# Image 0's first sums on VectorE in 512-column blocks, and GpSimd's x sums in 512-column blocks

### What is the reference?

```python
# x: (16, 1024, 32, 32), fp32; Wt, Wp, Wg: (512, 1024); Wz: (1024, 512)
t = einsum('oc,bchw->bohw', Wt, x)
p = einsum('oc,bchw->bohw', Wp, x)
g = einsum('oc,bchw->bohw', Wg, x)
# for each image, over all of its n = 512*1024 values, three orders o = 0, 1, 2:
att[o] = sum_n(alpha[o] * p**o * g)
y      = sum_o(att[o] * alpha[o] * t**o)
z = einsum('oc,bchw->bohw', Wz, y)
out = layer_norm_per_image(z) * gn_w + gn_b + x
```

### What does the change do?

In image 0 the eight first x sums move from GpSimd to VectorE, and with them the S3 sums. The weight sums are no longer written over the raw quarters, but into the places where their own low halves go later, so that the split of a sum works in place. All sums are taken block by block (512 columns) and no longer in pairs of blocks, and the order in which the weight operands of image 0 are split is another. In the images after the first, GpSimd's sums are the same ones, in 16 operations of 512 columns instead of 8 of 1024.

```diff
-A_ORDER = (0, 5, 1, 2, 3, 6, 4)
+A_ORDER = (0, 1, 2, 3, 5, 4, 6)
...
+        s1_raw, s3_raw = (sums_a[:, 8 * j + KB:8 * j + KX, :] for j in (4, 3))
+        s2_raw, s4_raw = sums_b[:, 0:KB, :], sums_b[:, KB:KX, :]
...
 # ScalarE, image 0
                         if j == 0:
-                            for c, landed in ((0, a22_early), (2, a22_landed)):
-                                act.wait_ge(landed, 16)
-                                a_split(a22_raw, 5, (c, c + 1))
-                                act.wait_ge(a_summed, c + 2)
-                                a_split(s2_raw, 1, (c, c + 1))
-                                for k in (c, c + 1):
-                                    b_split(b, 1, k)
+                            for k in range(KB):
+                                b_split(b, 1, k)
+                                act.wait_ge(a_summed, k + 1)
+                                a_split(s2_raw, 1, (k,))
...
 # VectorE
-            def a_sum(dst, in0, in1, c, op):
-                nc.vector.tensor_tensor(dst[:, c:c + 2, :], in0[:, c:c + 2, :], in1[:, c:c + 2, :],
-                                        op).then_inc(a_summed, 1)
+            def a_sum(dst, in0, in1, k, op, done=None):
+                nc.vector.tensor_tensor(dst[:, k, :], in0[:, k, :], in1[:, k, :], op).then_inc(done or a_summed, 1)
+
+            def first_b_sum(dst, in0, in1, k):
+                d, i0, i1 = (flat_t[:, 4 * buf + k, :] for buf in (dst, in0, in1))
+                nc.vector.tensor_tensor(d, i0, i1, ALU.subtract).then_inc(b_summed, 1)
...
 # VectorE, image 0
                         if j == 0:
-                            for c, landed in ((0, a21_early), (2, a21_landed)):
-                                a_split(a22_raw, 5, (c, c + 1))
-                                dve.wait_ge(landed, 16)
-                                dve.wait_ge(a_lo_ready, KB + 2 * c + 2)
-                                a_sum(a22_raw, a21_raw, a22_raw, c, ALU.add)
-                                dve.wait_ge(a_summed, c + 1)
-                                a_sum(s2_raw, a22_raw, a11_raw, c, ALU.subtract)
-                                a_split(s2_raw, 1, (c, c + 1))
-                                for k in (c, c + 1):
-                                    b_split(b, 1, k)
+                            for k in range(KB):
+                                dve.wait_ge(b12_early if k < 2 else b_landed[R12], 16)
+                                dve.wait_ge(b_lo_ready, k + 1)
+                                first_b_sum(R11, R12, R11, k)
+                                dve.wait_ge(b22_early if k < 2 else b_landed[R22], 16)
+                                dve.wait_ge(b_summed, 2 * k + 1)
+                                first_b_sum(RT, R22, R11, k)
+                                dve.wait_ge(a22_early if k < 2 else a22_landed, 16)
+                                dve.wait_ge(a21_early if k < 2 else a21_landed, 16)
+                                a_sum(s1_raw, a21_raw, a22_raw, k, ALU.add, s1_summed)
+                                dve.wait_ge(s1_summed, k + 1)
+                                a_sum(s2_raw, s1_raw, a11_raw, k, ALU.subtract)
+                                b_split(b, 1, k)
+                                a_split(s2_raw, 1, (k,))
+                            for k in range(KB):
+                                a_sum(s3_raw, a11_raw, a21_raw, k, ALU.subtract)
...
                         elif j == 2:
-                            a_split(a21_raw, 3)
-                            a_split(a12_raw, 6)
+                            a_split(s3_raw, 3)
                         elif j == 3:
-                            a_split(a22_raw, 4)
+                            a_split(a22_raw, 5)
+                            a_split(s1_raw, 4)
...
+                    if isinstance(b, int) and b == 0 and j == 1:
+                        for k in range(KB):
+                            a_sum(s4_raw, a12_raw, s2_raw, k, ALU.subtract)
+                    elif isinstance(b, int) and b == 0 and j == 3:
+                        a_split(s4_raw, 6)
...
 # GpSimd
-            def b_sum(dst, in0, in1, c, op):
-                d, i0, i1 = (flat_t[:, 4 * buf + 2 * c:4 * buf + 2 * c + 2, :] for buf in (dst, in0, in1))
+            def b_sum(dst, in0, in1, k, op):
+                d, i0, i1 = (flat_t[:, 4 * buf + k, :] for buf in (dst, in0, in1))
                 nc.gpsimd.tensor_tensor(d, i0, i1, op).then_inc(b_summed, 1)
 
             def b_sums(b):
...
+                if isinstance(b, int):
+                    pool.wait_ge(b_lo_ready, KB * 3)
+                else:
+                    for k in range(KB):
                         pool.wait_ge(b_landed[R12], 16 * b + 16)
-                    pool.wait_ge(b_lo_ready, KB * STAGES * b + 2 * c + 2)
-                    b_sum(R11, R12, R11, c, ALU.subtract)
...
+                        pool.wait_ge(b_lo_ready, KB * STAGES * b + k + 1)
+                        b_sum(R11, R12, R11, k, ALU.subtract)
                         pool.wait_ge(b_landed[R22], 16 * b + 16)
-                    pool.wait_ge(b_summed, 8 * b + 2 * c + 1)
-                    b_sum(RT, R22, R11, c, ALU.subtract)
-                if isinstance(b, int):
-                    for c in (0, 2):
-                        pool.wait_ge(a_summed, c + 1)
-                        nc.gpsimd.tensor_tensor(a21_raw[:, c:c + 2, :], a11_raw[:, c:c + 2, :],
-                                                a21_raw[:, c:c + 2, :], ALU.subtract).then_inc(s3_ready, 1)
-                for c in range(2):
-                    pool.wait_ge(b_summed, 8 * b + 4)
-                    b_sum(R12, R22, R12, c, ALU.subtract)
-                for c in range(2):
+                        pool.wait_ge(b_summed, 16 * b + 2 * k + 1)
+                        b_sum(RT, R22, R11, k, ALU.subtract)
+                for k in range(KB):
+                    pool.wait_ge(b_summed, 16 * b + 8)
+                    b_sum(R12, R22, R12, k, ALU.subtract)
+                for k in range(KB):
                     pool.wait_ge(b_landed[R21], 16 * b + 16)
-                    pool.wait_ge(b_lo_ready, KB * (STAGES * b + 1) + 2 * c + 2)
-                    b_sum(RT, R21, RT, c, ALU.subtract)
+                    pool.wait_ge(b_lo_ready, KB * (STAGES * b + 1) + k + 1)
+                    b_sum(RT, R21, RT, k, ALU.subtract)
```

More of the change, by code:

```diff
@@ L92, in rbf_nonlocal_block @@
         with ExitStack() as phase1:
+            with nc.sbuf_tensor("sums_a", [P, 48, HALF], FP32) as sums_a:
+                pass
             split_a = phase1.enter_context(nc.sbuf_tensor("split_a", [P, 48, HALF], FP32R))
-            with nc.sbuf_tensor("s2_raw", [P, KB, HALF], FP32) as s2_raw:
+            with nc.sbuf_tensor("sums_b", [P, 2 * KB, HALF], FP32) as sums_b:
                 pass
@@ L170, in rbf_nonlocal_block @@
         a_summed = sem("a_summed")
-        s3_ready = sem("s3_ready")
+        s1_summed = sem("s1_summed")
         b_hi_ready = sem("b_hi_ready")
@@ L233, in load_b @@
                 done = 4 * STAGES * (b - 1)
-                sp.wait_ge(b_summed, 8 * (b - 1) + 8)
+                sp.wait_ge(b_summed, 16 * (b - 1) + 16)
                 sp.wait_ge(b_lo_ready, done + 4 * 2 + 4)
@@ L363, in stage @@
                 for k in range(KB):
-                    if isinstance(b, int) and b == 0 and j == 1:
-                        pe.wait_ge(a_lo_ready, KB + 2 * (k - k % 2) + 2 + k % 2 + 1)
-                    elif isinstance(b, int) and b == 0:
+                    if isinstance(b, int) and b == 0:
                         pe.wait_ge(a_lo_ready, KB * A_ORDER.index(j) + k + 1)
@@ L521, in b_split @@
                 elif j == 1:
-                    act.wait_ge(b_summed, 8 * b + 2 * (k // 2) + 2)
+                    act.wait_ge(b_summed, 16 * b + 2 * k + 2)
                 elif j == 3:
-                    act.wait_ge(b_summed, 8 * b + 5 + k // 2)
+                    act.wait_ge(b_summed, 16 * b + 8 + k + 1)
                 elif j == 4:
-                    act.wait_ge(b_summed, 8 * b + 2 * (k // 2) + 1)
+                    act.wait_ge(b_summed, 16 * b + 2 * k + 1)
                 else:
-                    act.wait_ge(b_summed, 8 * b + 7 + k // 2)
+                    act.wait_ge(b_summed, 16 * b + 12 + k + 1)
                 if not (isinstance(b, int) and b == 0 and j == 0):
@@ L539, in copy_p1 @@
                 if isinstance(b, int) and b == 0:
-                    act.wait_ge(a_summed, 4)
-                    act.wait_ge(s3_ready, 2)
+                    act.wait_ge(a_summed, 2 * KB)
                 else:
@@ L549, in copy_g @@
                 if isinstance(b, int) and b == 0:
-                    act.wait_ge(a_lo_ready, STAGES * KB)
+                    act.wait_ge(a_lo_ready, KB * A_ORDER.index(5) + KB)
                 else:
@@ L573, in pg_image @@
                         elif j == 2:
-                            act.wait_ge(s3_ready, 2)
-                            a_split(a21_raw, 3)
```

(58 more changed lines are left out.)

### Where does the old version spend its time?

One profiled execution on the slowest core, in us unless ns is written; L12 is line 12 of the kernel. 1 busy time (PEld: TensorE's weight loads), 2 busy tenths in 40 slices (PEclk: granted clock), 3 DMA queues, 4 the chain that ended last, 5 costly groups with the idle time before them and its releaser, 6 DMA issues.

```text
span 2650.8 us, 33913 instructions
## 1 busy us (share of the span) xinstructions
PE 2551.4 (96%) x11202; PEld 2098.8 (79%) x11202; DVE 1961.9 (74%) x2789; ACT 875.2 (33%) x1295; POOL 553.6 (21%) x274
## 2 busy tenths in 40 slices
PE   6999999999999999999999999999999999999995
PEld 5787777778777778777888888887888888888884
DVE  8766677776677776667867788777777777877778
ACT  4222222222222222222434333443334433344333
POOL 4321233331133332123011110111001110111103
PEclk8999999999999999999999999999999999999998
DMA  4111111111111111111425443553335434354334
GB/s 149 46 61 64 48 63 47 47 47 63 63 47 59 39 44 63 63 48 48 143 80 191 147 138 115 175 183 134 138 128 183 175 128 136 136 190 169 133 140 162
DMA packets 111385, 280.56 MB, mean 106 GB/s; under 512 B 7840, under 2 KB 7840, under 8 KB 111264
## 3 DMA queue, kind: packets, MB, share of 16 engines
q1 hardware_dynamic: 93984, 216.04, 24.3%
q10 hardware_dynamic: 17280, 62.92, 6.0%
HBM read 211.82 MB, written 67.11 MB: 105 GB/s over the span
## 4 chain that ended last, share of the span: by engine, by line
PE 75%; DVE 12%; issue 8%; ACT 3%; ACTq 0%; DVEq 0%; POOL 0%; POOLq 0%
PE bank_b L355 13%; PE bank_a L355 13%; PE bank_a L357 12%; PE bank_a L356 12%; PE bank_b L357 12%; PE bank_b L356 12%; DVE flat_t L808 3%; DVE split_b L790 3%; DVE x_lo L907 2%; DVE flat_t L796 2%; ACT x_hi L611 1%; DVE fin L1006 1%; ACT fin L671 1%; ACT y_hi L651 0%; ACT split_b L535 0%
## 5 line engine op out<-in xcount | busy, mean ns | idle before, releaser
L790 DVE TENSOR_TENSOR split_b<-flat_t,split_b 128x512 fp32r<-128x512 f32 x448 | 441.8, 992 | 348.2 <-ACT split_b L535 348.2
L535 ACT CAST split_b<-flat_t 128x512 fp32r<-128x512 f32 x448 | 278.7, 623 | 900.4 <-PE bank_a L357 426.7
L1184 POOL TENSOR_TENSOR flat_t<-flat_t 128x1024 f32<-128x1024 f32 x128 | 349.2, 2738 | 863.7 <-DVE split_b L790 859.6
L355 PE MATMUL bank_b<-split_b,split_a 128*128 128x512 f32 x768 | 301.6, 393 | 29.7 <-DVE split_b L790 29.6
L355 PE MATMUL bank_a<-split_b,split_a 128*128 128x512 f32 x768 | 300.6, 391 | 21.4 <-DVE split_b L790 21.4
L356 PE MATMUL bank_b<-split_b,split_a 128*128 128x512 f32 x768 | 300.5, 391 | 0.0
L357 PE MATMUL bank_b<-split_b,split_a 128*128 128x512 f32 x768 | 300.2, 391 | 0.0
L356 PE MATMUL bank_a<-split_b,split_a 128*128 128x512 f32 x768 | 299.4, 390 | 0.0
L357 PE MATMUL bank_a<-split_b,split_a 128*128 128x512 f32 x768 | 299.3, 390 | 0.0
L907 DVE TENSOR_TENSOR x_lo<-x_raw,x_hi 128x1024 fp32r<-128x1024 f32 x128 | 216.2, 1689 | 95.7 <-ACT x_hi L611 95.6
L611 ACT CAST x_hi<-x_raw 128x1024 fp32r<-128x1024 f32 x128 | 134.9, 1054 | 339.7 <-PE bank_a L357 180.8
(11 more groups left out here) (119 smaller groups left out, 4767.8 us busy)
## 6 DMA issues: line engine op xcount, KB each, us to landing
x_raw<-in_x_dram SPq DMA_DIRECT2D x132, 512.0 KB, 3.8
flat_t<-in_x_dram SPq DMA_DIRECT2D x61, 1024.0 KB, 4.9
fin<-in_x_dram SPq DMA_DIRECT2D x120, 512.0 KB, 5.2
out_dram<-fin ACTq DMA_DIRECT2D x116, 512.0 KB, 3.7
flat_t<-in_x_dram SPq DMA_DIRECT2D x4, 512.0 KB, 9.3
flat_t<-in_wpg_t_dram SPq DMA_DIRECT2D x4, 512.0 KB, 10.1
z_sb<-in_wt_t_dram SPq DMA_DIRECT2D x4, 512.0 KB, 5.3
z_sb<-in_wz_t_dram SPq DMA_DIRECT2D x4, 512.0 KB, 6.4
```

The source lines that it names most:

```text
L355: nc.tensor.matmul(bank, hi_w, hi_x, start=first, stop=False, skip_group_check=resumed)
L535: nc.scalar.copy(b_hi[:, k, :], flat_t[:, 4 * B_FROM[j] + k, :]).then_inc(b_hi_ready, 1)
L790: nc.vector.tensor_tensor(b_lo[:, k, :], flat_t[:, 4 * B_FROM[j] + k, :], b_hi[:, k, :].bitcast(FP32), ALU.subtract).then_inc(b_lo_ready, 1)
L1184: nc.gpsimd.tensor_tensor(d, i0, i1, op).then_inc(b_summed, 1)
```

### How fast was the old version?

| what | value |
|---|---|
| time, median of 3 runs | 2655.45 us (2654.43 to 2655.7) |
| the profiled execution | 2652.6 us, its span 2650.8 us |
| TensorE busy | 2551.4 us (96%) |
| VectorE busy | 1961.9 us (74%) |
| ScalarE busy | 875.2 us (33%) |
| GpSimd busy | 553.6 us (21%) |
| TensorE busy in 0 to 10, 10 to 20, 20 to 30, 30 to 40, 40 to 50, 50 to 60 us | 4.38, 8.31, 1.12, 6.41, 8.39, 10.00 us |
| granted TensorE clock in the same stretches (1.00 is full) | 1.00, 1.00, 0.63, 0.84, 0.68, 1.00 |
| GpSimd's x sums (line 1184), 128x1024 | 128, mean 2738 ns |
| VectorE's split of one 128x512 block of x while GpSimd is idle (208 to 256 us) | 0.69 us |

### What was expected?

TensorE was taken to bound the phase, stopping only for low halves VectorE hands over late because of GpSimd's sums. Later images' 27 us plus image 0's net 7 us gave 34 us off 2655.45: 2621 us, range 2607 to 2640.

### Faster or slower?

The edit saved 1.2% of the run time.

The changed kernel takes 2624.81 us (median of 4 runs, 2623.92 to 2625.62), the kernel before 2655.57 us beside it (median of 4 runs, 2654.43 to 2659.01): 30.8 us less, a ratio of 0.9882 with a 95% interval of 0.9865 to 0.9899. The profiled execution took 2623.92 us, its span is 2622.0 us.

The account below looks back on a forecast made before the run.

Parts of the forecast that it names:

- Later images, forecast 1.8 us each, 27 us: Images after the first: 512-column GpSimd sums end TensorE's 2.0 us wait, gaining 1.8 us in each of 15 images, 27 us.
- a blocked operation would cost 1.4 us: Steady images: a VectorE operation blocked by a 512-column GpSimd sum should take about 1.4 us; a 512-column split took 2.84.
- not 1.28: Steady images: each 512-column GpSimd sum takes near 1.28 us, judged from its two 512-column operations at the end.
- The fourth block did become tight: Steady images: the fourth block, behind the one that ends the wait, becomes tight; no size was given.
- Image 0, forecast 7 us: Image 0: VectorE takes over eight x sums and the S3 sums while GpSimd is silent; net gain 7 us.
- not 34: Image 0: the last block of the second product comes near 34 us, against 44 before.
- not 3, were lost in the fourth product: Image 0, fourth product: about 3 us are given back where GpSimd's late sums meet VectorE's new ones.
- The strongest way to slower: Every collision costs VectorE a fixed 2.2 us: about 3 us more an image, time near 2700 us; slower had chance 0.06.
- the silent one, that the second phase keeps its length: Second phase: left out of the prediction's sum, so taken to last as long as before.

### Why the prediction came close, and where its sum was off

The main cause of the gain is the size of GpSimd's operations. While GpSimd summed 1024 columns, an operation of VectorE with both operands in SBUF lasted 2.84 to 2.88 us instead of 0.69, and TensorE waited 2.0 us in each of 15 images for the third block of the second product. With 512 columns the same operation lasts 1.77 us and the wait is gone. With the 512-column sums alone, and image 0 as before, the kernel took 2623.7 us against 2655.1, as much off as the whole change (2624.8); with the same sums handed over in pairs of blocks as before, 2618.9. So the shorter collision is enough, and earlier blocks are not needed.

The rule behind it is in the Trainium skill, SBUF — State Buffer, section "Who interferes with whom": a VectorE instruction with two SBUF inputs contends with a GpSimd instruction that reads SBUF, and the one that comes second is blocked until the other has finished. The trace agrees: the blocked operation's 1.77 us follow the sum's 1.67, while VectorE's reads of PSUM banks, with one operand in SBUF, kept their 0.6 to 0.7 us in the midst of the same sums.

Point by point:

- Later images, forecast 1.8 us each, 27 us: the mechanism held, and an image became 1.95 us shorter (78.44 to 76.48), 29.3 us. That a blocked operation would cost 1.4 us was too low: sums that meet VectorE's splits and products take 1.67 us, not 1.28, which came from two operations that ran while VectorE read banks, and a blocked operation took 1.77. The fourth block did become tight, as forecast; it costs 0.3 us an image, and that is the handover by blocks, since with pairs an image took 76.16 us.
- Image 0, forecast 7 us: 6.8 us, by luck, as errors cancel. The second product's last block was ready at 31 us, not 34, against 44 before, and the clock, which the forecast left out, gave some 2.3 us more by an estimate: in the kernel before, at a granted clock of 0.68 from 40 to 50 us, eleven steps between this product's last matmuls took 0.43 us each instead of 0.23. But 5.0 us, not 3, were lost in the fourth product, because VectorE's eight operations in a row held GpSimd's first late sum for 5.89 us, and another 1.7 us in the fifth, where TensorE's granted clock fell (0.83 from 60 to 70 us), so that a lead of 14.0 us shrank to 6.8.
- The strongest way to slower, a fixed 2.2 us for every collision: it fell, as a collision costs 1.77 - 0.69 = 1.1 us with the short sums.
- The step that failed is the silent one, that the second phase keeps its length. It became 7.4 us longer. VectorE's program has 29 instructions more ahead of its loops, and at each of the five restarts of its second loop it now stands still for 1.2 to 1.7 us, as its sequencer pauses a second time after the branch, for 2.2 to 2.5 us; TensorE's lead falls by 4.7 us over them. The kernel before with 29 empty instructions on VectorE took 3.8 us more and showed the same gaps; the kernels with VectorE's old program showed none. Another 1.7 us are a stretch at the lower clock near the end. The two kernels with short sums and VectorE's old program lost 1.5 and 1.6 us there too, so the longer program is not needed for that; 1 us stays open.

So the move of image 0's sums, the larger part of the diff, brought little: with image 0 changed alone the kernel took 2651.7 us against 2654.8, 8.3 us gained in the first phase and most of it given back in the second. The first phase's 36.2 us, less those 7.4, are the 28.8 us between the two spans.

### What carries over to other kernels?

Where VectorE and GpSimd both work from SBUF, an operation of one sets how long an operation of the other can be held, so the long operations of the engine that is off the critical path should be cut until a collision fits into the slack of the critical one; finer handover is another change, and may cost. Compare a loop that a change does not touch before and after as well: with instructions added ahead of it, it may restart later. A block of work moved to an engine should not run there without a pause while the other engine holds what comes next; this is read from one trace, and no run tried it.

### What did the runs show of the hardware that was not expected?

- The two engines do not always take turns. While GpSimd's sums ran back to back, VectorE got one operation through for each; but GpSimd's first sum at 39 us of the changed kernel waited through VectorE's eight operations (5.89 us for a sum of 1.3 us), all of which kept their 0.6 us.
- 29 instructions added ahead of VectorE's loops, empty ones too, brought 1.2 to 1.7 us of idle time to each restart of its second loop, which holds two images' work. The restarts showed none with the shorter program. With either program the sequencer paused for 2.7 to 3.0 us at the branch, hidden by work already handed over; with the longer one it paused once more, for 2.2 to 2.8 us.
- With TensorE as busy before (8.0 of 10 us in both) and during the same ten microseconds near the end (7.53 us), the granted clock stayed at the full 2.4 GHz in the kernel before and was 0.83 of it on average in the changed one.
